# Edge sort ahead of a graph-attention layer: work moved into waits, row lookups summed on TensorE, ScalarE building part of the one-hots of loop two

## The chip, the cores and the metric

The kernel runs on one core of a Trainium2 chip. The metric is the time of one execution on the device in microseconds, lower is better. All times of a profile are counted from its first instruction.

## The reference

A graph-attention layer over 6,250 nodes and 100,000 edges, then a mixture-of-experts layer, both with residuals. Cut to what matters here:

```python
h = layernorm(x)                                   # x: 6250 x 256
feats = einsum('nf,hfo->hno', h, W)                # 4 heads of 64
z = (feats @ a_self)[:, src] + (feats @ a_neigh)[:, dst]
e = where(z > 0, z, 0.2 * z) * edge_weight
alpha = segment_softmax(e, src)                    # over the edges of one src
x = x + relu(segment_sum(alpha * feats[dst], src) + bias)
x = x + layer_norm(top-2 of 8 experts (layernorm(x)) + layernorm(x))
```

The edges come in no order of `src`. The kernel must bring all edges of a group of 32 nodes (a bucket; there are 196) together before it can take the softmax.

## The kernel before

**The sort.** Edges lie in SBUF as 128 partitions by 784 columns. They are sorted by bucket in two passes of a radix sort, by the high digit (13 values) and then by the low one (16 values). Each pass is the same in form. VectorE makes a mask for each digit value (`place_among`, L1217) and counts the ranks; TensorE sums over partitions (`count`, L638) and ScalarE copies the sums out; VectorE works out first rows and adds them (`first_rows`, `pick`), which gives each edge a place; TensorE sums the masked places over the digit values with an identity (`sum_places`, L648); VectorE splits a place into a row and a slot (`split_place`, L1248). `chosen` (L1261) then finds for each row of a block where in DRAM it goes: a compare and multiply over all digit values (a product), and a reduction. Its result, with a little arithmetic, is `put1` or `put2`.

**The two loops.** Then comes a loop over pairs of blocks. Loop one has 56 steps, loop two 60. In a step VectorE (`spread_block`, L1333) builds the slots' marks in PSUM, the one-hots of the rows (14 columns of 128 rows in loop one, 16 of 96 in loop two) and the spread records; TensorE multiplies them (`permute`, L665); ScalarE copies the result into one of four staging buffers (`stage`, L964); GpSimd stores the rows of each block with an indirect DMA, a scatter (L573 and L586), two for each step. In loop one ScalarE builds 3 of the 14 one-hots (`mark_rows`, L983: one Abs for each column, then one Relu over all). A step of loop one takes three VectorE instructions of 0.28, 1.61 and 0.61 us. Scatters of loop two add into four copies of DRAM, so each step waits for the scatters two steps back.

**What shares loop two.** Each of its first 49 steps is a `table_step`: TensorE turns a tile of normalized nodes, permutes the blocks, and projects the tile; ScalarE copies the turned tile, normalizes the next but one, stages the blocks, and copies the projected tile into `table_rows`, which SyncE stores (L498). In SyncE's queue the list of buckets by run (`bucket_of`, L1424, 14 instructions on VectorE) is stored and loaded back (L489 to L493) ahead of these stores. After 49 steps the scores of the nodes are stored in 16-byte pieces (L501).

**The layer norm.** Each tile's sum and squares are taken by ScalarE (`take_stats`, L975), for 16 tiles ahead of loop one and 33 between the loops; then Sqrt on ScalarE, and a reciprocal and its pair on VectorE.

**Waits.** Semaphores are set by hand. On VectorE `step(...)` waits for the instruction itself, `step.mark` only counts it. Instructions of an engine run in the order in which they are written.

Of the kernel before, what the change touches and what calls it, by code (L numbers as in the profile page):

```python
# [9 lines left out]
I32 = mybir.dt.int32  # L10
U32 = mybir.dt.uint32
ALU = mybir.AluOpType
# [3 lines left out]
P = 128  # L16
# [32 lines left out]
ACT_COLS = 3  # L49
# [61 lines left out]
def gnn_ffn(nc, x, src, dst, edge_weight, W, a_self, a_neigh, bias, Wr, br, W1, b1, W2, b2, gamma, beta, out,  # L111
            table, self_scores, sorted_edges, bucket_list):
    with ExitStack() as ctx:
# [60 lines left out]
        run1 = arena[:, 0:SIZE1]  # L174
        delta1 = arena[:, 1456:1456 + SIZE1 + BLOCKS1]
        step1 = arena[:, 3024:3024 + SIZE1 + BLOCKS1]
        picked1 = arena[:, 4592:4592 + SIZE1 + BLOCKS1]
        sum1 = arena[:, 6160:6160 + BLOCKS1]
        put1_i = arena[:, 6272:6272 + 3 * BLOCKS1].bitcast(I32).rearrange("p (k b) -> p k b", k=3)
# [27 lines left out]
        delta2 = arena[:, 0:SIZE2 + BLOCKS2]  # L207
        step2 = arena[:, 2040:2040 + SIZE2 + BLOCKS2]
        picked2 = arena[:, 4080:4080 + SIZE2 + BLOCKS2]
        sum2 = arena[:, 6120:6120 + BLOCKS2]  # L210
# [10 lines left out]
        blank = half(at_slots, ROWS2 * REC2 // P)  # L221
# [47 lines left out]
        squares = w_prod[:, 1, 1, :]  # L269
        reset = w_prod.rearrange("p k a d -> p (k a d)")[:, 0:RUNS // 2].bitcast(BF16)  # L270
        act_rows = sb("act_rows", [P, STEPS1, ACT_COLS])
# [78 lines left out]
        groups_paired = sem("groups_paired")  # L350
        put1_ready = sem("put1_ready")
# [4 lines left out]
        act_marks_built = sem("act_marks_built")  # L356
        block1_summed = sem("block1_summed")
# [94 lines left out]
        def _(sp):  # L452
# [5 lines left out]
            for dram, tile in ((src, row_i), (dst, col_i), (edge_weight, wgt)):  # L458
# [3 lines left out]
            sp.dma_start(parts1.rearrange("(p b) w -> p b w", p=P)[:, 0:BLOCKS2, :],  # L462
                         blank[:, 0:BLOCKS2 * REC1].rearrange("p (b w) -> p b w", w=REC1)).then_inc(parts1_cleared, 16)
# [16 lines left out]
            for n in range(COPIES):  # L480
                sp.dma_start(parts2[n].rearrange("(p r) w -> p (r w)", p=P), blank).then_inc(parts2_cleared, 16)

            for n in range(4):
                sp.wait_ge(scattered1[n], 2 * 16 * STEPS1 // 4)
            sp.dma_start(recs.rearrange("p n k -> p (n k)").rearrange("p (b w) -> p b w", w=REC1),
                         parts1.rearrange("(p b) w -> p b w", p=P)[:, 0:BLOCKS2, :]).then_inc(recs_loaded, 16)

# [7 lines left out]
            with sp.Fori(0, (TILES - 1) // 2) as i:  # L495
                for b in range(2):
                    sp.wait_ge(table_built, 2 * i + b + 1)
                    sp.dma_start(table[bass.ds(i * (2 * P) + b * P, P), :], table_rows[:, b, :]).then_inc(table_stored[b], 16)  # L498
# [42 lines left out]
        def _(pool):  # L541
# [33 lines left out]

            pool.wait_ge(put2_ready, 1)
# [59 lines left out]
        def _(pe):  # L636
# [42 lines left out]
            def permute2(s, b):  # L679
                permute(s, b, BLOCK2_COLS, BLOCK2_ROWS, REC2, spread2_built, block2_summed, block2_staged)  # L680
# [1102 lines left out]
```

## Time and profile before

| | |
|---|---|
| median of 3 runs | 2161.67 us (2159.01 to 2163.38) |
| the profiled execution | 2160.47 us; its span, first to last instruction, 2158.7 us |
| shares of the chain that ended last | GpSimd 27%, TensorE 23%, issue 19%, VectorE 13%, DMA 11% |
| loop one, scatters | 77.75 to 219.22 us |
| loop two, scatters | 321.67 to 543.33 us |
| VectorE in `chosen`: the product (L1265) | 1.85 us in pass one, 2.34 us in pass two |
| VectorE between the loops, last multiply of `pick` | ends at 290.39 us |
| ScalarE busy from 360 to 380 us, in loop two | 9.31 us (a step of that loop takes 3.43) |

An engine's row in a timeline has its start, its duration, the line and the operation, what it writes and reads, how many, and in brackets how long the engine was idle before it and what ended that. Durations of neighbours can overlap a little, since instructions are pipelined; the pitch from start to start is then the cost. "issue" is time in which the engine waited for nothing that the profile shows.

### The profile page before, as it was taken

The numbers are of one execution on the slowest core, as the hardware profiler recorded it, in microseconds if no ns is written. First come the engines' busy times: TensorE is split into PE (matmuls) and PEld (weight loads), VectorE is DVE, ScalarE is ACT, GpSimd is POOL, SyncE is SP. The second block draws the span as 40 slices with busy tenths as digits, with TensorE's granted clock in tenths as the row PEclk, the third lists the DMA queues.
The fourth block names the chain that finished last, engine by engine and source line by source line (L and its number), as shares of the span: only waits on it lengthen the run. The fifth ranks groups of instructions, "written<-read, shape, count | busy, mean of one in ns | idle before, by whom it ended". The sixth has DMA issues, their size and how long they took to land.

```text
span 2158.7 us, 67165 instructions
## 1 busy us (share of the span) xinstructions
PE 1355.4 (63%) x21303; PEld 1010.2 (47%) x21303; DVE 1615.1 (75%) x5141; ACT 1282.3 (59%) x5599; POOL 1180.6 (55%) x1160
## 2 busy tenths in 40 slices
PE   1122226563466677677667766766776467999997
PEld 0111115442355555455555555555555223666666
DVE  7998599997478788787887787877877893444444
ACT  2766274440478787878778788788787223222231
POOL 2477008886677777777777777777777320000000
PEclk9555559995666656765665566567556557999998
DMA  7000003237433333333333333333333001000000
GB/s 254 4 7 6 19 17 50 39 50 20 136 108 106 107 106 107 105 108 106 107 106 107 105 108 106 107 106 107 107 106 108 9 0 44 20 20 19 19 19 22
DMA packets 121269, 157.08 MB, mean 73 GB/s; under 512 B 65333, under 2 KB 91273, under 8 KB 120714
## 3 DMA queue, kind: packets, MB, share of 16 engines
q0 software_dynamic: 59264, 121.41, 22.7%
q1 hardware_dynamic: 61962, 35.16, 6.2%
q8 instruction: 20, 0.33, 0.1%
q14 instruction: 23, 0.19, 0.0%
HBM read 135.72 MB, written 20.77 MB: 72 GB/s over the span
## 4 chain that ended last, share of the span: by engine, by line
POOL 27%; PE 23%; issue 19%; DVE 13%; DMA 11%; ACT 4%; DVEq 1%; ACTq 0%; SPq 0%; POOLq 0%
POOL arena L602 15%; DMA arena<-table,idx 9%; PE psum L890 8%; PE psum L900 8%; POOL parts L586 7%; POOL parts L573 5%; PE psum L807 4%; DVE arena L1508 4%; DMA parts<-arena,put 1%; PE psum L867 1%; ACT w_prod L980 1%; PE psum L770 1%; DVEq L436 1%; ACT X L978 1%; DVE ez L1531 1%
## 5 line engine op out<-in xcount | busy, mean ns | idle before, releaser
L602 POOL DMA_INDIRECT arena<-table,idx x880 | 849.2, 965 | 268.7 <-issue 213.6
L1508 DVE SCALAR_TENSOR_TENSOR arena<-arena,shrink,psum 128x65 f32 x1760 | 491.4, 279 | 65.4 <-DVE arena L1508 2.9
L1088 ACT ACTIVATE arena<-psum,neg_max 128x64 f32<-128x64 f32 x1760 | 385.1, 330 | 125.5 <-DVE mx L1576 125.3
L807 PE MATMUL psum<-arena 64*32 64x65 f32 x14080 | 273.0, 282 | 8.4 <-DVE arena L1508 3.2
L770 PE MATMUL psum<-ident_b,in_bucket 128*128 128x128 bf16 x220 | 54.3, 247 | 343.9 <-DVE ez L1531 338.7
L1068 ACT COPY ss_blocks<-ss_rows 32x4 f32 x1760 | 247.6, 187 | 13.2 <-issue 5.5
L807 PEld LDWEIGHTS psum<-arena 64*32 64x32 f32 x14080 | 215.5, 133 | 43.8 <-issue 16.0
L670 PE MATMUL psum<-arena 128*96 128x64 f16 (+1 forms) x1744 | 91.6, 207 | 214.0 <-DVE arena L1346 149.8
L787 PE MATMUL psum<-ident,arena 128*128 128x128 f32 x880 | 222.0, 404 | 2.2 <-DVE arena L1547 2.2
L795 PE MATMUL psum<-ident,arena 128*128 128x128 f32 x880 | 222.2, 400 | 1.8 <-ACT arena L1088 1.3
L586 POOL DMA_INDIRECT parts<-arena,put x120 | 172.2, 1435 | 63.1 <-issue 34.1
L1341 DVE TENSOR_TENSOR arena<-arena,psum 128x1536 f16<-128x1536 f32 (+3 forms) x116 | 195.1, 1682 | 0.0
L770 PEld LDWEIGHTS psum<-ident_b,in_bucket 128*128 128x128 bf16 x220 | 22.2, 101 | 360.4 <-issue 300.2
L670 PEld LDWEIGHTS psum<-arena 128*96 128x96 f16 (+1 forms) x1744 | 80.3, 123 | 232.1 <-issue 160.2
L890 PE MATMUL psum<-arena 128*128 (+2 forms) x416 | 172.8, 574 | 13.8 <-DMA b_col<-in_L_ffn_b_dram 11.4
L787 PEld LDWEIGHTS psum<-ident,arena 128*128 128x128 f32 x880 | 175.7, 217 | 9.4 <-DVE arena L1547 6.9
L1079 ACT COPY arena<-psum 128x512 f32<-128x512 f32 x220 | 128.4, 584 | 82.3 <-PE psum L795 81.9
L900 PE MATMUL psum<-arena 128*128 128x256 f32 x784 | 172.5, 381 | 0.0
L1531 DVE TENSOR_TENSOR ez<-psum,arena 128x16 f32<-128x16 f32 x220 | 38.4, 175 | 169.3 <-DMA arena<-table,idx 165.4
L900 PEld LDWEIGHTS psum<-arena 128*128 128x128 f32 x784 | 149.9, 191 | 25.3 <-issue 5.3
L795 PEld LDWEIGHTS psum<-ident,arena 128*128 128x128 f32 x880 | 141.1, 197 | 36.5 <-issue 27.8
L1731 DVE TENSOR_TENSOR arena<-arena,psum 128x256 f32<-128x256 f32 x49 | 20.6, 421 | 177.2 <-PE psum L900 177.1
(272 smaller groups left out, 2406.0 us busy)
## 6 DMA issues: line engine op xcount, KB each, us to landing
arena<-table,idx POOLq DMA_INDIRECT x880
table<-arena SPq DMA_DIRECT2D x49, 132.0 KB
X<-in_x_dram SPq DMA_DIRECT2D x1, 6144.0 KB
out_dram<-arena SPq DMA_DIRECT2D x12, 512.0 KB, 2.9
parts<-arena SPq DMA_DIRECT2D x4, 1040.0 KB, 9.6
parts<-arena,put POOLq DMA_INDIRECT x232, 2.7
arena<-parts SPq DMA_DIRECT2D x12, 256.0 KB, 4.8
arena<-in_L_ffn_W_dram SPq DMA_DIRECT2D x4, 512.0 KB, 4.9
```

The lines of the kernel that those rows point to most:

```text
L586: pool.indirect_dma_start(parts2[n % COPIES], bass.IndirectOffsetOnAxis(ap=put2[0:BLOCK2_ROWS, n:n + 1], axis=0), staged[0:BLOCK2_ROWS, s ...
L602: pool.indirect_dma_start(rows_ring[:, c, :], None, table, bass.IndirectOffsetOnAxis(ap=idx[:, c:c + 1], axis=0)).then_inc(rows_gathered[j ...
L670: mm = pe.matmul(bank[(2, 5)[b]][0:rows, c // cols * width:(c // cols + 1) * width], onehot[:, b, c * rows:(c + 1) * rows], spread_recs[:, ...
L787: mm = pe.transpose(bank[b][:, c * P:(c + 1) * P], scores[:, b, c * P:(c + 1) * P], ident[:, :])
L795: mm = pe.transpose(bank[2][:, c * P:(c + 1) * P], probsT[:, b, c * P:(c + 1) * P], ident[:, :])
L807: mm = pe.matmul(bank[3 + 2 * b + e][h * ROWS:(h + 1) * ROWS, c * (F_OUT + 1):(c + 1) * (F_OUT + 1)], probs[at, b, c * P + h * ROWS:c * P ...
L890: mm = pe.matmul(bank[f % 4][:, 0:n], w1[:, f // 4, k, (f % 4) * P:(f % 4 + 1) * P], hnT[:, k, at], start=(k == 0), stop=(k == 1))
L900: mm = pe.matmul(bank[4 + t % 2][:, 0:D], hidden[:, b, f, t * P:(t + 1) * P], w2[:, f // 4, f % 4, :], start=(f == 0), stop=(f == 7))
L1068: act.copy(ss_blocks[c * ROWS:(c + 1) * ROWS, b, e, c * HEADS:(c + 1) * HEADS].unsqueeze(1), ss_rows[c * ROWS:(c + 1) * ROWS, bass.ds(k, 1 ...
L1088: e = act.activation(probsT[:, b, at], bank[b][:, at], ACT.Exp, bias=neg_max[:, LANES * j + 1 + c:LANES * j + 2 + c])
L1341: vec.tensor_tensor(onehot[:, b, 0:own * rows].rearrange("p (c r) -> p c r", r=rows), row[:, 0:own].unsqueeze(2).broadcast_to([P, own, rows]),
L1508: ins = vec.scalar_tensor_tensor(here, here, shrink[:, j % 3, n:n + 1], bank[3 + 2 * (j % 2) + e][:, c * (F_OUT + 1):(c + 1) * (F_OUT + 1) ...
```

## The change

Work is put in another order, and three things are done by another engine.

- Ahead of loop one VectorE extracts the keys alone; the packing of the edges' planes comes after `place_among`. After `pick` the work on runs and groups and the first half of the lookup (`lookup_steps`) come before `split_place`.
- `chosen` is split: `lookup` does the product in pieces of four digit values, and TensorE sums them with 14 or 17 f32 products (`sum_lookup`). The arithmetic for `put1` and `put2` comes after the first step of its loop.
- VectorE takes the statistics of 33 tiles with `bn_stats` while the records are loaded back after loop one. Their terms come after the second `place_among`; the reciprocal of the standard deviation comes before the copy of `base`.
- In loop two ScalarE builds 2 of the 16 one-hots (`mark_rows2`), in each step after it normalizes and before it stages.
- The bucket list is built inside loop two, after step 23, and the work on `reset` moves from step 30 to step 48. SyncE stores 26 tables, then handles the list, then stores the others.
- ScalarE's sums over the weights move behind loop one. The zeroed area is a fifth as large and is read five times by each clearing DMA. Several tiles lie at other addresses.

```diff
-ACT_COLS = 3
+ACT_COLS, ACT_COLS2 = 3, 2
@@ SyncE
+            def store_tables(i): ...
+            with sp.Fori(0, 13) as i:
+                store_tables(i)
             sp.wait_ge(buckets_known, 1)
...
-            with sp.Fori(0, (TILES - 1) // 2) as i:
+            with sp.Fori(13, (TILES - 1) // 2) as i:
+                store_tables(i)
@@ GpSimd
+            pool.wait_ge(lookup2_built, 5)
+            pool.memset(table_rows[:, :, :], 1.0).then_inc(ones_set, 1)
             pool.wait_ge(put2_ready, 1)
-            pool.memset(table_rows[:, :, :], 1.0).then_inc(ones_set, 1)
@@ TensorE
+            def sum_lookup(at, picked, rows, blocks, built, summed):
+                for k in range(rows):
+                    if k % 4 == 0:
+                        pe.wait_ge(built, k // 4 + 1)
+                    mm = pe.matmul(bank[at][:, 0:blocks], ident[:, :], picked[:, k * blocks:(k + 1) * blocks],
+                                   start=(k == 0), stop=(k == rows - 1))
+                mm.then_inc(summed, 1)
+            sum_lookup(3, picked1, HIGHS + 1, BLOCKS1, lookup1_built, lookup1_summed)
...
+            sum_lookup(6, picked2, DIGIT + 1, BLOCKS2, lookup2_built, lookup2_summed)
@@ ScalarE, between the loops
             act.copy(where2...).then_inc(where2_copied, 1)
-            for n in range(EARLY_TILES, TILES):
-                take_stats(n)
+            act.wait_ge(x_terms_ready, 1)
             act.activation(moments[:, 4, :], moments[:, 3, :], ACT.Sqrt, ...).then_inc(std_ready, 1)
@@ ScalarE, loop two
                 copy_xnT(s, r % 2)
                 if not isinstance(s, int) or s + 2 < TILES:
                     normalize(s + 2, r % 2)
+                mark_rows2(s + 1, (r + 1) % 2)
                 stage2(s, r)
                 build_table(...)
@@ VectorE, ahead of loop one
             place_among(mask1, rank1, key1, range(HIGHS), BLOCK1_COLS - 1, columns_counted)
+            (seven instructions that pack the planes, moved from ahead of it)
...
-            split_place(place1_u, ..., places1_summed, ...)
+            vec.wait_ge(places1_masked, 4)
             (run1, delta1, last1, in_group)
+            lookup_steps(delta1, step1, HIGHS, BLOCKS1)
+            split_place(place1_u, ..., places1_summed, ...)
-            chosen(sum1, picked1, first1, delta1, step1, HIGHS, BLOCKS1)
-            (put1 arithmetic)
+            lookup(picked1, first1, step1, HIGHS, BLOCKS1, lookup1_built)
...
+            spread1(0, 0)
+            vec.wait_ge(lookup1_summed, 1)
+            (put1 arithmetic)
+            spread1(1, 1)
@@ VectorE, between the loops
+            for n in range(EARLY_TILES, TILES):
+                step.mark(vec.bn_stats(stats[:, n, :], X[:, n, :]))
...
             vec.tensor_tensor(spread2...).then_inc(block_rows_spread, 1)
+            vec.wait_ge(std_ready, 1)
+            step(vec.reciprocal(moments[:, 4, :], moments[:, 4, :]))
+            vec.tensor_tensor(moments[:, 5, :], ...).then_inc(moments_ready, 1)
             vec.wait_ge(base_ready, 1)
             vec.tensor_copy(base[:, :], bank[3][:, 0:BUCKETS]).then_inc(base_read, 1)
...
+            lookup_steps(delta2, step2, DIGIT, BLOCKS2)
+            split_place(place2_u, ..., places2_summed, ...)
+            lookup(picked2, first2, step2, DIGIT, BLOCKS2, lookup2_built)
@@ VectorE, loop two
+            spread2_step(0, 0)
+            vec.wait_ge(lookup2_summed, 1)
+            vec.tensor_scalar(put2[:, :], bank[6][:, 0:BLOCKS2], ...).then_inc(put2_ready, 1)
+            spread2_step(1, 1)
-            with vec.Fori(1, STEPS2 // 4) as i:
+            with vec.Fori(1, STEPS2 // 5) as i: ...
+            (bucket list, 14 instructions)
+            with vec.Fori(STEPS2 // 5, STEPS2 * 2 // 5) as i: ...
             vec.wait_ge(buckets_loaded, 32)
             (reset)
-            with vec.Fori(STEPS2 // 4, STEPS2 // 2) as i:
+            with vec.Fori(STEPS2 * 2 // 5, STEPS2 // 2) as i:
```

## Rows read from the trace of the kernel before

**Rows 1.** GpSimd's timeline: ends of loop one, start of two, its stall.
```profile
77.75 1.18 POOL L573 DMA_INDIRECT parts<-arena,put  x1 [34.35 <-ACT arena L968]
...
218.26 0.96 POOL L573 DMA_INDIRECT parts<-arena,put  x1 [0.30 <-issue]
...
321.67 1.49 POOL L586 DMA_INDIRECT parts<-arena,put  x1 [13.60 <-ACT arena L968]
...
509.16 1.41 POOL L586 DMA_INDIRECT parts<-arena,put  x1 [12.10 <-ACT arena L968]
```

**Rows 2.** VectorE's timeline ahead of loop one.
```profile
7.31 1.54 DVE L1206 TENSOR_SCALAR arena<-arena 128x784 uint16<-128x784 uint16 x1
...
9.84 0.36 DVE L1210 CAST arena<-arena 128x784 f16<-128x784 uint16 x1
...
13.98 3.63 DVE L1220 TENSOR_SCALAR arena<-arena 128x784 f16<-128x784 f16 x13
...
29.29 0.54 DVE L1290 TENSOR_SCALAR arena<-arena 128x1456 uint16<-128x1456 f16 x1 [5.38 <-ACT arena L927]
...
51.49 0.97 DVE L1252 TENSOR_SCALAR arena<-psum 128x784 uint16<-128x784 f32 x1 [2.08 <-PE psum L655]
...
68.78 2.78 DVE L1266 TENSOR_REDUCE arena<-arena 128x112 f32<-128x1568 f32 x1
```

**Rows 3.** TensorE's timeline between the loops.
```profile
253.34 5.08 PE L726 MATMUL psum<-arena,ones 120*128 120x480 f32 x8 [2.25 <-DVE arena L1396]
```

**Rows 4.** VectorE's timeline: after loop one, and batch statistics late in the span.
```profile
225.19 0.96 DVE L1373 TENSOR_SCALAR arena<-arena 128x960 uint16<-128x960 uint16 x1 [11.07 <-DMA arena<-parts]
...
1748.85 1.06 DVE L1628 BATCH_NORM_STATS2 stats<-X 128x6 f32<-128x256 f32 x3
```

**Rows 5.** Timelines of VectorE and ScalarE around where2, Sqrt and the bucket list.
```profile
260.24 1.16 DVE L1404 TENSOR_SCALAR arena<-arena 128x1920 int32<-128x1920 int32 x1 [0.91 <-ACT arena L1025]
...
306.59 1.28 ACT L1028 ACT_TABLE_LOAD   x1
...
308.26 0.47 DVE L1420 RECIPROCAL moments<-moments 128x49 f32<-128x49 f32 x1 [0.79 <-ACT moments L1028]
...
308.89 0.42 DVE L1424 SCALAR_TENSOR_TENSOR scratch<-base,run_f,ones 128x196 f32<-128x196 f32 x1
...
315.41 0.17 DVE L1426 TENSOR_SCALAR bucket_of_i<-bucket_of 128x14 int32<-128x14 f32 x1
```

**Rows 6.** VectorE's timeline ahead of loop two.
```profile
292.45 1.16 DVE L1252 TENSOR_SCALAR arena<-psum 128x960 uint16<-128x960 f32 x1 [2.06 <-PE psum L655]
...
303.30 3.85 DVE L1266 TENSOR_REDUCE arena<-arena 128x120 f32<-128x2040 f32 x1
```

**Rows 7.** ScalarE's groups by line, 75 to 210 us: count, busy us, mean ns, idle before.
```profile
L988 ACT ACTIVATE arena<-iota_f,act_rows 128x128 f16<-128x128 f32 x163 | 53.6, 391 | 4.3 <-issue 4.0
L992 ACT ACTIVATE arena<-arena,ones 128x384 f16<-128x384 f16 x54 | 33.2, 614 | 1.8
```

**Rows 8.** VectorE's timeline in loop two: the one-hots, four steps apart.
```profile
326.22 1.75 DVE L1341 TENSOR_TENSOR arena<-arena,psum 128x1536 f16<-128x1536 f32 x1
...
339.83 1.75 DVE L1341 TENSOR_TENSOR arena<-arena,psum 128x1536 f16<-128x1536 f32 x1
```

**Rows 9.** Timelines of VectorE and GpSimd: the work on reset, and early gathers.
```profile
417.52 1.98 DVE L1448 TENSOR_TENSOR arena<-arena 128x1759 f32<-128x1759 int32 x1
...
417.74 3.04 POOL L586 DMA_INDIRECT parts<-arena,put  x1 [0.30 <-issue]
421.09 2.83 POOL L586 DMA_INDIRECT parts<-arena,put  x1 [0.30 <-issue]
...
428.85 1.41 POOL L586 DMA_INDIRECT parts<-arena,put  x1 [1.50 <-DMA parts<-arena,put]
...
568.66 0.96 POOL L602 DMA_INDIRECT arena<-table,idx  x1 [0.32 <-issue]
...
568.95 0.69 DVE L1547 TENSOR_TENSOR arena<-arena,ez 128x512 f32<-128x512 f32 x1
```

More of the change, by code:

```diff
@@ L220, in gnn_ffn @@
         staged = half(at_slots + 3328, 4 * 2 * REC2).rearrange("p (b n) -> p b n", b=4)
-        blank = half(at_slots, ROWS2 * REC2 // P)
+        BLANKS = 5
+        blank = half(at_low + 7232, ROWS2 * REC2 // P // BLANKS)
+        assert ROWS2 * REC2 % (P * BLANKS) == 0 and BLOCKS2 * REC1 % BLANKS == 0
         loaded = half(at_low, COPIES * 8 * 8 * REC2).rearrange("p (a t n k) -> p a t n k", a=COPIES, t=8, k=PLANES)
@@ L486, in _, with store_tables @@
                          parts1.rearrange("(p b) w -> p b w", p=P)[:, 0:BLOCKS2, :]).then_inc(recs_loaded, 16)
+            def store_tables(i):
+                for b in range(2):
+                    sp.wait_ge(table_built, 2 * i + b + 1)
+                    sp.dma_start(table[bass.ds(i * (2 * P) + b * P, P), :], table_rows[:, b, :]).then_inc(table_stored[b], 16)
+            with sp.Fori(0, 13) as i:
+                store_tables(i)
             sp.wait_ge(buckets_known, 1)
@@ L1047, in _ @@
                     table_step(4 * i + r, r)
+                step.restart()
             for s in range(TILES // 4 * 4 - 4, TILES):
@@ L1433, in spread2_step @@
                 spread_block(s, b, cols, BLOCK2_ROWS, BLOCK2_SLOTS, row2[:, at], slot2[:, at], recs[:, at, :],
-                             spread2_built)
+                             spread2_built, ACT_COLS2)
             set_iota()
-            for s in range(2):
-                spread2_step(s, s)
+            spread2_step(0, 0)
+            vec.wait_ge(lookup2_summed, 1)
+            vec.tensor_scalar(put2[:, :], bank[6][:, 0:BLOCKS2], pid_f[:, 0:1], None, ALU.add).then_inc(put2_ready, 1)
+            spread2_step(1, 1)
             step.restart()
-            with vec.Fori(1, STEPS2 // 4) as i:
+            with vec.Fori(1, STEPS2 // 5) as i:
+                for b in range(2):
+                    spread2_step(2 * i + b, b)
+                step.restart()
+            vec.wait_ge(base_read, 1)
+            for j in range(LIST):
+                step(vec.scalar_tensor_tensor(scratch[:, :], base[:, :], run_f[:, j:j + 1], ones[:, 0:BUCKETS],
+                                              ALU.is_le, ALU.mult, accum_out=bucket_of[:, j:j + 1]))
+            vec.tensor_scalar(bucket_of_i[:, :], bucket_of[:, :], -1.0, None, ALU.add).then_inc(buckets_known, 1)
+            step.restart()
+            with vec.Fori(STEPS2 // 5, STEPS2 * 2 // 5) as i:
                 for b in range(2):
```

184 lines of the change are left out of this document (103 added, 81 removed).

## The prediction

> **What bounds the kernel now.** I read the page's chain first, then the timelines of each engine up to 580 us; the diff touches nothing later. Two loops of indirect stores (scatters) order the edges, and in both the chain runs on GpSimd. In loop one the first and last of its 112 scatters begin at 77.75 and 218.26 us, a pitch of 1.266 us. In loop two 120 begin with the one at 321.67; an undisturbed one costs 1.41 us and 0.30 of issue, 1.71 in all, so its step of two scatters is 3.43 us [rows 1]. Late in that loop GpSimd stalls once for 12.10 us [rows 1], while the score table is stored in small pieces; the change leaves that.
>
> So what can be won lies ahead of loop one, between the loops, and in the other stalls of loop two; there VectorE is the path. A shorter VectorE step in a loop is worth nothing by itself.
>
> **Ahead of loop one.** The keys are needed first. Before, nine instructions lie between the load (7.31) and the first mask (13.98), 6.67 us; now only the extraction (1.54) and the cast (0.36) do, with their waits 1.95: **4.7 won**. The other seven, some 4.8 us, go behind the ranks, where VectorE waits 5.38 us for TensorE's counts and ScalarE's copy [rows 2]; were that cover gone, the 4.7 would be lost again. The smaller blank area readies the constants sooner, but the masks wait for the edges' tails, which aren't loaded earlier: nothing. ScalarE's 16 early statistics now come ahead of the sums over the weights, and still end before the row numbers are there.
>
> The wait of 2.08 us for the summed places is filled by work that came after it anyway: **2.1 won**. The reduction of 2.78 us goes to TensorE: **2.8 won** [rows 2]. Cutting the product into four costs 0.2. The put arithmetic (four small operations, 0.9) moves behind the first step. So the first step ends 4.7+2.1+2.8+0.9-0.2 = 10.3 us sooner.
>
> What is late next is the sum on TensorE: 14 f32 products with the identity, 112 columns, two passes each. The nearest row is four f32 products of 480 columns, eight passes in 5.08 us, also after a pause of TensorE [rows 3]: 0.64 us a pass. By columns alone 28 passes are 28x0.64x112/480 = 4.2 us; if short passes don't hide their weights, twice that, 8.4. I take 5.3, nearer the first, and 0.8 for the product ahead of them. VectorE covers 5.1 (the product 2.0, two small ones 0.6, the first step 2.4), so it waits 1.0 (0 to 4). Queued behind that wait are the put arithmetic, for which GpSimd waits, and the second step. GpSimd starts some 2.9 us after the end of the first step, where it was 2.1: 9.5 won. The next two steps reach it late by 0.7 more, since VectorE was held 2 us between first and second and is no faster than GpSimd here. **8.8 us** at the end of loop one.
>
> **Between the loops.** VectorE idles 11.07 us until the records are back; 33 batch statistics fill it. Three of them back to back take 1.06 us, each 0.41, so the pitch is 0.33 and 33 take 10.8 [rows 4]. VectorE wins only 8.2 of the 8.8, so the gap is 10.5: **-0.4** (0 to -3, should each cost its full 0.41). ScalarE is freed of these 33 tiles, but was in the way only for 0.79 us [rows 5].
>
> One move goes against the change. The wait for the standard deviation now stands ahead of VectorE's copy of base and of everything after it, and ScalarE issues Sqrt after its copy of where2. Before, VectorE went on with where2 at 260.24 us. Now ScalarE first does the table load (1.28) and Sqrt; in the old place the reciprocal followed 1.67 us after the load's start [rows 5]. So: load at 260.10, reciprocal 261.77, its pair done 262.40, base copied 0.30 later, where2 taken up at 262.70: **-2.5 us** (-1 to -3.9). All the work up to the places, and TensorE's sum of them, is queued behind it. The Trainium skill (ScalarE: Activation LUTs, Table sets: the hidden batching unit) puts a table load at about 2.7 us. The row has 1.28; by the page's figure the term would be -3.9.
>
> From the last multiply (it ends 2.06 ahead of 292.45, at 290.39) to the first scatter are 31.28 us. Gone: the wait for the places 2.06, the reduction 3.9, the put numbers 0.3, the old wait and its pair 1.4, the bucket list with its end 6.6 (from 308.89), two of 16 one-hots, 2/16 of 1.75 less overlap, 0.2: 14.5 [rows 5, 6, 8]. Added: the product in five 0.25, row numbers 0.15, a wait for the multiply 0.05. Then the first scatter hangs on a new chain: TensorE sums 17 products (6.1 us from the first piece, 4.8 to 9), turns tile 0, ScalarE copies and normalizes, builds its marks for the next step and only then stages. I add these up to 4.25 us after the step's end, where it was 2.63: -1.6. Together **+12.4**.
>
> The marks: a difference and a ramp cost 0.39 and 0.61 us in loop one [rows 7]; differences follow each other at 0.30. Two of 96 rows and a ramp of 192 in place of 384 are about 0.66+0.45 = 1.1. ScalarE's 1.6 us of work in a step of loop two become 2.7, under 3.43.
>
> **Loop two.** VectorE's four steps from 326.22 to 339.83 give 3.40 each [rows 8]; less the two one-hots it is 3.19. GpSimd stays at 3.43, so VectorE's lead grows 0.23 us a step: 1.7 at step 2, 6.8 at step 24. There the bucket list is put in, 14x0.47 and its end, 6.7 us: just covered; uncovered it would cost GpSimd 6.7. The work on reset, now at step 48, takes 5.4 of a lead of 5.6 or more. Before, that work cost GpSimd 1.63+1.42 in two long scatters and 1.2 (1.50 less the issue) behind them: 4.25 [rows 9].
>
> Two effects meet there, lead and a held start. The scatter at 417.74 begins while VectorE works on two SBUF inputs (417.52 to 419.50), and is longer by 1.63: what was left of that instruction, 1.76, less 0.13. But the gather at 568.66 had such an instruction begin 0.29 after its start, 0.69 long, and kept its 0.96 us [rows 9]. So it seems that only a start is held. The list's 14 instructions have two SBUF inputs as well, but are 0.42 long and leave gaps: four starts held for 0.25 make 1.0 us. Reset again costs 2.5 (0 to 3.5). Together 3.5 against 4.25: **+0.8** (-5 to +4). The Trainium skill (GPSIMD Engine Reference, Key points) says that GpSimd contends for SBUF with VectorE instructions of two SBUF inputs, without saying that a start alone is held. By that rule taken whole the list costs 14x0.42 = 5.9 in place of 1.0.
>
> The stores of the table are split in SyncE's queue: after 26 of them it waits for the list, stores and reloads it. VectorE writes the list at step 24, so SyncE finds it ready, and ScalarE needs the next table buffer two steps (6.9 us) later. On GpSimd's queue the memset of ones now stands ahead of the wait for put2, under TensorE's sum: hidden. The small additions for the statistics lie in VectorE's wait for the group totals.
>
> **Sum.** 8.8-0.4-2.5+12.4+0.8 = 19.1 us. The profiled execution took 2160.47 us (span 2158.7); it becomes 2141.4. The median of the runs is 1.2 above it: **2142.6 us**.
>
> **Rivals.**
> 1. The list closes GpSimd's way for its whole length: 4.9 dearer, 2147.5. For it the stretched scatters, against it the gather that wasn't. Chance 0.12.
> 2. TensorE's sums run at their upper bounds, 3 us each, and the steps after them start late by 1 to 3: 2149 to 2152. For it the pause ahead of each. 0.11.
> 3. Nothing new waits: Sqrt's wait covered after all, no start held, sums covered: 2137. 0.08.
> 4. The gain is not passed on: the list's DMAs delay scatters, or the late stall grows by what is won; within 0.2% of 2161.7. 0.06.
> 5. The other side: ScalarE becomes loop two's pace. The place is the table step; the price is 49 times what its step exceeds 3.43 us. It decides from 0.39 above, 3.82, which takes marks of 2.2 us in place of 1.1; there the gain is gone, at marks of 2.6 the time is about 2180. Against it are rows 7, by which even loop one's larger set takes 1.6. 0.05.
> The forecast itself (2138 to 2147) has 0.56.
>
> About 0.2% (4.3 us) is what runs of this kernel can tell from none. Faster: 0.56+0.12+0.11+0.08 = 0.87; within: 0.07 (rival 4 and a share of faults not thought of); slower 0.06. The range 2136 to 2152 leaves out rivals 4 and 5 and the tails.
>
> **What would show it.** First scatter of loop one near 68 us, last near 209.5; records used near 217; VectorE standing 1.6 us for Sqrt before it takes up where2; first scatter of loop two near 303; at the list no gap of GpSimd above 1 us; the stall of 12 us still there; from the edge phase on only a shift. A scatter pitch above 1.71, or ScalarE without idle time in loop two, would make it wrong.

## The result and the profile after

The changed kernel takes 2136.35 us (median of four runs, 2135.62 to 2139.45), the kernel before 2161.28 beside it. The ratio is 0.9889, with a 95% interval of 0.9877 to 0.9901: 1.1% faster. The forecast was 2142.6, in a range of 2136 to 2152, so the time lies 0.35 us inside the range's lower end. The profiled execution took 2139.45 us with a span of 2137.7; before it was 2160.47 and 2158.7, so the profiled pair differs by 21.0 where the forecast's sum had 19.1.

GpSimd's timeline of the changed kernel: both loops' first scatters, loop one's last, the late stall with a new one behind it, and the first gather of the edge phase.

```profile
69.35 1.18 POOL L590 DMA_INDIRECT parts<-arena,put  x1 [26.29 <-DVE put L1407]
...
210.17 0.96 POOL L590 DMA_INDIRECT parts<-arena,put  x1 [0.31 <-issue]
...
305.43 1.49 POOL L604 DMA_INDIRECT parts<-arena,put  x1 [6.42 <-ACT arena L987]
...
491.30 1.41 POOL L604 DMA_INDIRECT parts<-arena,put  x1 [11.80 <-ACT arena L987]
...
506.79 1.41 POOL L604 DMA_INDIRECT parts<-arena,put  x1 [2.09 <-ACT arena L987]
...
543.41 1.04 POOL L620 DMA_INDIRECT arena<-table,idx  x1 [0.93 <-POOL idx L615]
```

Against [rows 1] the first scatter of loop one comes 8.4 us sooner, the last 8.1, and the first of loop two 16.2. The first gather stood at 558.46 before, so 15.1 us are won there. The other 5.9 us of the profiled pair come from code that is the same in both kernels.

VectorE's timeline of the changed kernel: the keys, the wait for ScalarE that the moved packing filled, the put arithmetic, the statistics and the records; then the reciprocal, base and where2; the put numbers of loop two, and the one-hots four steps apart.

```profile
7.61 1.54 DVE L1247 TENSOR_SCALAR arena<-arena 128x784 uint16<-128x784 uint16 x1 [3.13 <-DMA arena<-in_edge_weight_dram]
...
24.91 0.54 DVE L1335 TENSOR_SCALAR arena<-arena 128x1456 uint16<-128x1456 f16 x1 [0.43 <-ACT arena L956]
...
67.89 0.33 DVE L1404 TENSOR_SCALAR arena<-psum,pid_f 128x112 int32<-128x112 f32 x1 [2.09 <-PE psum L687]
...
207.27 10.87 DVE L1420 BATCH_NORM_STATS2 stats<-X 128x6 f32<-128x256 f32 x33
218.06 0.95 DVE L1424 TENSOR_SCALAR arena<-arena 128x960 uint16<-128x960 uint16 x1
...
256.04 0.47 DVE L1463 RECIPROCAL moments<-moments 128x49 f32<-128x49 f32 x1 [9.91 <-ACT moments L1062]
...
256.94 1.15 DVE L1469 TENSOR_SCALAR arena<-arena 128x1920 int32<-128x1920 int32 x1
...
302.07 0.34 DVE L1499 TENSOR_SCALAR put<-psum,pid_f 128x120 int32<-128x120 f32 x1 [0.40 <-PE psum L687]
...
305.90 1.55 DVE L1384 TENSOR_TENSOR arena<-arena,psum 128x1344 f16<-128x1344 f32 x1
...
318.72 1.55 DVE L1384 TENSOR_TENSOR arena<-arena,psum 128x1344 f16<-128x1344 f32 x1
```

The wait of 5.38 us in [rows 2] is down to 0.43, and VectorE's idle time of 11.07 us in [rows 4] is filled: the statistics end where the records' use begins. The one-hots of four steps give 3.20 us a step, where [rows 8] had 3.40. The new wait of 2.09 us at L1404 is TensorE's sum.

TensorE's timeline: the sum of the first lookup, and the sum of where2. ScalarE's: its copy of where2, then the table load and the root.

```profile
61.53 6.32 PE L687 MATMUL psum<-arena,ident 128*128 128x112 f32 x28
...
246.18 6.38 PE L755 MATMUL psum<-arena,ones 120*128 120x480 f32 x8 [2.25 <-DVE arena L1458]
...
252.59 1.76 ACT L1059 CAST arena<-psum 128x1920 int32<-128x1920 f32 x1 [10.40 <-PE psum L755]
254.37 1.28 ACT L1062 ACT_TABLE_LOAD   x1
255.67 0.34 ACT L1062 ACTIVATE moments<-moments,eps 128x49 f32<-128x49 f32 x1
```

The eight products of L755 are the same instructions as in [rows 3], behind the same pause of 2.25 us, and take 6.38 us where they took 5.08.

### The profile page after: what moved, and what is told of

It is laid out like the page before. It is cut to its first block, busy times and chain, and to the rows that moved or that the text cites. A ratio compares the mean times of both kernels' runs of the same rounds, so it can differ in the third digit from the quotient of the medians.

```text
span 2137.7 us, 67530 instructions
## 1 busy us (share of the span) xinstructions
PE 1372.3 (64%) x21365; PEld 1026.9 (48%) x21365; DVE 1612.0 (75%) x5186; ACT 1298.1 (61%) x5614; POOL 1172.5 (55%) x1160
## 4 chain that ended last, share of the span: by engine, by line
PE 28%; issue 22%; DVE 20%; POOL 14%; DMA 11%; DVEq 3%; ACT 1%; SPq 0%; POOLq 0%; ACTq 0%
POOL arena L620 12%; DMA arena<-table,idx 10%; PE psum L919 8%; PE psum L929 8%; DVE arena L1581 6%; PE psum L836 4%; PE psum L698 3%; DVE arena L1389 2%; DVEq L445 2%; POOL parts L604 1%; DMA parts<-arena,put 1%; PE psum L723 1%; PE psum L799 1%; DVE ez L1604 1%; DVE arena L1279 1%
## 5 line engine op out<-in xcount | busy, mean ns | idle before, releaser
L604 POOL DMA_INDIRECT parts<-arena,put x120 | 170.9, 1425 | 57.1 <-issue 32.9
L1384 DVE TENSOR_TENSOR arena<-arena,psum 128x1344 f16<-128x1344 f32 (+3 forms) x116 | 183.2, 1579 | 0.0
L929 PEld LDWEIGHTS psum<-arena 128*128 128x128 f32 x784 | 148.9, 190 | 24.9 <-issue 5.3
```

The lines of the kernel that those rows point to most:

```text
L604: pool.indirect_dma_start(parts2[n % COPIES], bass.IndirectOffsetOnAxis(ap=put2[0:BLOCK2_ROWS, n:n + 1], axis=0), staged[0:BLOCK2_ROWS, s ...
L929: mm = pe.matmul(bank[4 + t % 2][:, 0:D], hidden[:, b, f, t * P:(t + 1) * P], w2[:, f // 4, f % 4, :], start=(f == 0), stop=(f == 7))
L1384: vec.tensor_tensor(onehot[:, b, 0:own * rows].rearrange("p (c r) -> p c r", r=rows), row[:, 0:own].unsqueeze(2).broadcast_to([P, own, rows]),
```

## The experiments

Milestones of one execution each, in us: where loop one's first and last scatter, loop two's first scatter and the first gather begin, the length from first to last gather, and the rest from there to the end.

```
kernel           L1 first  L1 last  L2 first  1st gather  gathers  rest    span
before               77.75   218.26    321.67      558.46   1116.1  484.2  2158.7
before_again         78.07   218.43    322.14      560.78   1115.4  483.3  2159.4
changed              69.35   210.17    305.43      543.41   1114.1  480.2  2137.7
after_again          68.35   209.44    303.71      540.97   1115.7  479.7  2136.4
sqrt_early           67.92   208.78    301.70      540.59   1114.1  480.6  2135.2
no_marks2            68.36   209.54    302.24      548.56   1111.1  479.8  2139.5
list_before          69.08   209.91    310.75      545.58   1110.6  478.9  2135.1
sums_on_vector       71.26   211.65    309.34      545.40   1112.6  480.2  2138.2
keys_late            73.48   214.28    308.99      544.93   1114.4  479.2  2138.6
stats_on_act         67.80   208.62    305.71      542.07   1111.6  480.6  2134.2
marks5               67.72   208.55    303.57      553.40   1114.4  480.3  2148.1
scores_spread        68.26   209.32    303.36      531.31   1116.0  478.9  2126.2
best1                69.17   210.07    303.80      532.24   1110.3  480.6  2123.1
best2                68.90   209.74    303.45      528.71   1110.6  480.5  2119.8
```

The ten profiles with an unaltered front begin loop one at 67.72 to 69.35, mean 68.5, so one execution's milestone is good to about 0.8 us. Below, stretches are compared rather than ends: from L1 last to L2 first ("between") the changed kernel takes 95.3 and 94.3, and from L2 first to its last scatter ("loop two") 220.2 and 220.1; before it was 103.4 and 103.7, and 220.2 and 220.5.

**Both kernels once more.** No edit.

> The changed kernel once more, unaltered, for a second profile. In the first one the changed parts gave 15.1 us by the first gather behind loop two (558.46 to 543.41) and 21.0 at the end, so 6 us came from code that is the same in both. If those 6 us hang on where the granted clock's changes fall, milestones up to the first gather repeat within 0.5 us, and what is won behind it comes out different by some microseconds. Rival: a constant gain, so that the stretch behind the first gather repeats within 0.5 us as well.

> The kernel before once more, unaltered, for a second profile. Behind the first gather the first profile of before took 1600.2 us, those of five changed kernels 1589.5 to 1595.4, in code that is the same in all. Theory: this is a phase that differs from execution to execution (which gathers are held by a VectorE operation, when the clock comes to full), so the second profile's 116.0 us per 80 gathers and its end may come out up to 6 us otherwise, while its milestones up to the first gather (558.5) repeat within 1.5 us. Rival: it is a property of the kernel before, and 1600 repeats within 1 us.

(The 116.0 in the second is a slip: 80 gathers of before take 101.5 us.) after_again has a median of 2137.80 us (ratio to before 0.9895, 0.9879 to 0.9912). Both expectations missed by half: the milestones up to the first gather did not repeat within 0.5 and 1.5 us (543.41 and 540.97; 558.46 and 560.78), and the stretch behind it did within 1.1 and 1.6 us. The two pairs of profiles together: first gather 17.4 us sooner (15.1 and 19.8 in the one and the other pairing), the gathers 0.8 shorter, the rest 3.8 shorter, the span 22.0. So the gap in unchanged code is 4.6 us and not a chance of one profile, and most of it lies behind the last gather.

There it has two sources. The first is the stage in which 49 tiles of tokens are turned, ScalarE's line L1137 before and L1178 after. ScalarE's groups by line from 1750 to 1795 us before and from 1733 to 1776 us after read: count, busy us, mean ns, idle before.

```profile
L1137 ACT ACTIVATE arena<-psum 128x128 f32 (+1 forms) x49 | 13.6, 277 | 19.5 <-PE psum L867 19.3
```

```profile
L1178 ACT ACTIVATE arena<-psum 128x128 f32 (+1 forms) x49 | 13.6, 277 | 17.1 <-PE psum L896 16.8
```

ScalarE waits 2.4 us less for TensorE. From its first to its last instruction the stage takes 35.3 us in both profiles of before and 32.9 to 33.0 in all twelve of changed kernels, at a mean granted clock of 0.50 to 0.55 in both groups. So 2.4 of the 3.8 come with the change, in a stage that the diff doesn't touch; what in the change brings them no run separates. The second is the long matmul stage. Windows of before, then of the changed kernel: stretch, length, busy time and count of PE, PEld, DVE, ACT, POOL, granted clock, DMA share, GB/s.

```profile
1806.30:2127.00 320.70, 318.31 (x1113) 209.04 (x1112) 138.08 (x400) 99.28 (x136) 0.00 (x0) 1.00 0.05 17
2127.10:2130.40 3.30, 3.30 (x11) 2.76 (x11) 3.20 (x10) 2.07 (x4) 0.00 (x0) 0.50 0.46 159
2130.60:2150.90 20.30, 15.98 (x75) 13.72 (x73) 10.91 (x32) 0.30 (x1) 0.00 (x0) 1.00 0.02 8
```

```profile
1788.10:2129.30 341.20, 335.14 (x1194) 224.05 (x1192) 151.93 (x440) 99.95 (x139) 0.00 (x0) 1.00 0.05 17
```

TensorE's clock comes to its full 2.4 GHz in this stage, and in the changed kernel it stays there for 341 us, until TensorE is done. In the kernel before it falls to 1.2 GHz for 3.4 us, some 32 us ahead of the end, while TensorE is busy. Counted back from the end, the same instructions lie within 0.1 us of each other up to 14.6 us in both kernels, and ahead of the break they lie 1.7 us further back in the kernel before: the break costs half its length. The two sources make 4.1 us, 0.3 more than the 3.8; what gives the 0.3 back is not placed. best1 and stats_on_act have the break too. Why it comes in some executions is open.

**sqrt_early: the root ahead of the copy.**

```
-            act.wait_ge(block_rows_summed, 1)
-            act.copy(where2.rearrange("p (m n) -> p m n", m=4), psum[:, 4:8, 0:4 * BLOCKS2]).then_inc(where2_copied, 1)
             act.wait_ge(x_terms_ready, 1)
...
             act.activation(moments[:, 4, :], moments[:, 3, :], ACT.Sqrt, bias=eps[:, 0:1], scale=1.0 / D).then_inc(std_ready, 1)
+            act.wait_ge(block_rows_summed, 1)
+            act.copy(where2.rearrange("p (m n) -> p m n", m=4), psum[:, 4:8, 0:4 * BLOCKS2]).then_inc(where2_copied, 1)
```

> ScalarE takes the square root (and its table load) before its copy of the block rows instead of behind it; nothing else differs. Theory: VectorE's stand for the root before L1469 is work on the path, so where2's use begins near 254.4 instead of 256.9 and everything behind comes 2.5 us sooner: 2.5 us faster, about 2133.9 against 2136.4. Rival: the copy of the block rows is itself late then (it waits for TensorE's slow sum), or VectorE then waits for something else of the same length; under 0.5 us won, 2136.

Measured: 2137.71 us (ratio 0.9896, 0.9879 to 0.9912), no gain. Yet the wait went as expected. Timelines of ScalarE and VectorE in sqrt_early:

```profile
240.20 1.28 ACT L1060 ACT_TABLE_LOAD   x1
...
250.32 1.76 ACT L1062 CAST arena<-psum 128x1920 int32<-128x1920 f32 x1 [8.49 <-PE psum L755]
...
252.11 1.16 DVE L1469 TENSOR_SCALAR arena<-arena 128x1920 int32<-128x1920 int32 x1 [0.91 <-ACT arena L1062]
...
298.34 0.34 DVE L1499 TENSOR_SCALAR put<-psum,pid_f 128x120 int32<-128x120 f32 x1 [1.50 <-PE psum L687]
```

The root is done 8.5 us before the copy starts, and VectorE takes up where2 1.83 us behind TensorE's sum (244.16+6.12), where the changed kernel takes 4.38 (246.18+6.38 to 256.94): 2.55 won. It doesn't all arrive. TensorE's sum of the second lookup, in after_again and in sqrt_early, each with the window over it:

```profile
294.68 5.63 PE L687 MATMUL psum<-arena,ident 128*128 128x120 f32 x34 [6.22 <-DVE arena L1302]
...
294.60:300.40 5.80, 5.72 (x38) 5.72 (x38) 5.44 (x10) 2.08 (x5) 0.54 (x1) 0.71 0.01 3
```

```profile
291.50 6.80 PE L687 MATMUL psum<-arena,ident 128*128 128x120 f32 x34 [6.70 <-DVE arena L1302]
...
291.50:298.30 6.80, 6.79 (x36) 6.80 (x37) 5.31 (x8) 2.07 (x5) 0.54 (x1) 0.57 0.01 2
```

Starting sooner, the same 34 passes met a mean granted clock of 0.57 instead of 0.71 and took 1.2 us longer, and VectorE waited 1.50 for them instead of 0.33. "Between" is 92.9 against 94.3 in after_again, and in loop two a new stall of 2.07 appears, at 397.39, which makes it 221.6; no run shows where that stall comes from. So the step of the prediction is shown, and the gain was given back: 1.2 in the slower sum, 1.4 in loop two.

**no_marks2 and marks5: 0 and 5 of 16 one-hots on ScalarE in loop two.**

```
-ACT_COLS, ACT_COLS2 = 3, 2
+ACT_COLS, ACT_COLS2 = 3, 5
```

(for 0, mark_rows2, its waits and act_rows2 are taken out)

> ScalarE builds none of loop two's one-hots, VectorE all 16. Theory: VectorE's step goes back from 3.20 to about 3.40 us, it gains almost nothing on GpSimd's 3.43 per step, and the bucket list (6.7 us on VectorE at step 24) is no longer covered: GpSimd waits about 5 us there, and about 3 more for the reset; ScalarE's chain before the first scatter is about 1 us shorter. Sum: 6 to 8 us slower than the changed kernel, 2143. Rival: the late stall of 11.5 us at GpSimd, which is ScalarE's lateness, shrinks as ScalarE has 1.1 us less per step, and takes 2 or 3 us off: 2139 to 2141.

> ScalarE builds 5 of 16 one-hots in loop two instead of 2; all else as changed. Theory: ScalarE's step, about 3.0 us of work with two (idle 0.2 to 0.7 in 3.43), grows by 3 of 0.32 and by the longer Relu (some 0.3 to 0.5) to 4.2, above GpSimd's 3.43, while tables are built (49 steps): GpSimd waits for ScalarE every step once the lead is spent, 0.3 to 0.8 per step, 15 to 38 us, less the late stall of 11, which then is covered: first gather near 550 to 570 against 541 to 543. Rival: ScalarE's idle time in a step is larger than these rows show, since it waits for the engines beside it, and five cost under 5 us.

Without marks: 2137.61 us (ratio 0.9893, 0.9877 to 0.9910). Between falls by 2.1, to 92.7; loop two grows by 7.6 to 227.7. The stall behind the list is now 5.81 (6.11 less the issue of 0.30) where the changed kernel has 0.96. The late stall did not shrink, as the rival had it: GpSimd stands 2.98, 7.16 and 5.53 us there, where the changed kernel has 11.80 and 2.09. The theory's 6 to 8 stand as 5.5 at the end of loop two, but the time doesn't show them, 2137.61 beside 2137.80 in after_again; the gathers took 3.8 us less (below). With five, 2149.80 us in one run. ScalarE's timeline, one staging to the next, and GpSimd's, four steps apart:

```profile
331.75 0.26 ACT L987 CAST arena<-psum 96x128 f16<-96x128 f32 x1 [0.19 <-ACT arena L1011]
...
333.05 1.44 ACT L1007 ACTIVATE arena<-iota_f,act_rows 128x96 f16<-128x96 f32 x5
334.52 0.69 ACT L1011 ACTIVATE arena<-arena,ones 128x480 f16<-128x480 f16 x1
335.38 0.26 ACT L987 CAST arena<-psum 96x128 f16<-96x128 f32 x1 [0.17 <-ACT arena L1011]
```

```profile
332.29 1.41 POOL L604 DMA_INDIRECT parts<-arena,put  x1 [0.81 <-ACT arena L987]
...
347.08 1.41 POOL L604 DMA_INDIRECT parts<-arena,put  x1 [0.79 <-ACT arena L987]
```

ScalarE is the pace: its step is 3.63 with under 0.2 us idle, and GpSimd's 3.70 ((347.08-332.29)/4). Rival 5's price, 49 times what is above 3.43, makes 13.2; loop two grew by 12.2 to 232.4. Two marks (1.1 us) stay well below that point; this is where the other side begins. The expectation's step of 4.2 was too long: five differences take 1.44 together, 0.29 each.

**list_before: the bucket list ahead of loop two.** Its 14 operations and bucket_of_i stand in front of set_iota() again.

> The bucket list is computed ahead of loop two again, as in the kernel before, all else as changed. Theory: its 14 operations of 0.47 us lie on VectorE between the last multiply and the first step, so the first scatter of loop two comes 6.6 us later (near 312), and loop two is 1.4 us shorter, without the held starts (0.3) and the run-out lead (1.1): 5.2 us slower, 2141.6. Rival: behind the last multiply it is ScalarE and not VectorE that sets the first scatter, so part of the 6.6 is hidden: the first scatter near 309, 2 us slower, 2138.

2137.05 us (ratio 0.9891, 0.9875 to 0.9908). Between grows by 6.1 to 100.8 (from the last multiply on by 5.6), where the list with its end takes 6.6, so the rest hides little of it. Loop two shrinks by 2.9 to 217.3: the held starts of the list and the run-out lead go, and the second late stall falls from 2.09 to 0.65. Inside the loop the list costs 2.9 instead of 6.1; the move wins 3.2 by the end of loop two. The time doesn't show it: 5.2 us slower was expected, and it is level with the 2137.80 of after_again, as the gathers took 4.3 us less and the rest 1.0.

**sums_on_vector: both lookups reduced on VectorE.**

```
-            sum_lookup(3, picked1, HIGHS + 1, BLOCKS1, lookup1_built, lookup1_summed)
...
-            sum_lookup(6, picked2, DIGIT + 1, BLOCKS2, lookup2_built, lookup2_summed)
...
+            step(vec.tensor_reduce(sum1, picked1.rearrange("p (k b) -> p b k", b=BLOCKS1), AX_X, ALU.add))
...
+            step(vec.tensor_reduce(sum2, picked2.rearrange("p (k b) -> p b k", b=BLOCKS2), AX_X, ALU.add))
```

> VectorE reduces both row lookups itself again, TensorE sums neither. Theory: at loop one the reduction (2.8 us) takes the place of a wait of 2.1 for TensorE and of TensorE's short sums, so the first scatter comes 0.7 us later at most (69 to 70); at loop two VectorE's reduction of 3 to 4 us is back between the products and put, where TensorE's sum, done beside the products, costs 0.4: first scatter of loop two 3 to 4.5 us later in all, counted from the last of loop one. Rival: TensorE's sums were never late, and VectorE's reductions give no more than 1 us in all, since ScalarE's staging, not put, releases the first scatters.

2139.93 us in one run. The first scatter of loop one comes at 71.26, 2.8 behind the mean of 68.5, the last 2.2 behind: more than the 0.7 at most that was expected. In this edit put and its arithmetic stand ahead of the first step, which the expectation left out. Between grows by 2.9, just under the 3 to 4.5 expected, and loop two is 2.4 shorter. At its end 2.4 us are lost (527.11 against 525.62 and 523.83). TensorE's sums are worth that much, not the 6.7 us of reductions that they remove.

**keys_late: the seven packing operations ahead of the masks.**

> The packing of planes stands ahead of the masks again (seven VectorE operations, 4.7 us), all else as changed. Theory: VectorE is the path from the keys to the first scatter, and the wait for places that the packing filled comes back in part: first scatter of loop one 4.3 to 4.7 us later (near 73.5), and everything up to the first gather by the same. Rival: the ranks' sums on TensorE and ScalarE's copies set the path, and it costs under 3.

2140.28 us in one run. First scatter at 73.48, 5.0 behind the mean, and 4.9 at the last of loop one: the step is shown, all on the path. It doesn't all last: loop two is 1.5 shorter (218.7), and the first gather comes 2.7 later, not the 4.3 to 4.7 expected.

**stats_on_act: the 33 tiles' statistics on ScalarE.**

```
+            for n in range(EARLY_TILES, TILES):
+                take_stats(n)
...
-            for n in range(EARLY_TILES, TILES):
-                step.mark(vec.bn_stats(stats[:, n, :], X[:, n, :]))
```

> The statistics of the 33 later tiles are ScalarE's again, as in the kernel before, and VectorE's reciprocal and product stand behind the second step's work of loop two; all else as changed. Theory: ScalarE had them done late between the loops, so from the last scatter of loop one to the first of loop two it takes 2 to 5 us longer than the 94.3 to 95.3 of the changed kernel, although VectorE's stand for the root (2.5 us) goes; VectorE idles some 10 us again until the records are back. Rival: since VectorE's path loses the 2.5 and ScalarE has slack, it comes out 2 us shorter, and moving the statistics bought nothing.

2135.92 us in one run. Between is 97.1, 2.3 longer, the lower end. VectorE now waits 3.23 us for the root inside loop two's first steps. Moving the statistics is worth 2.3 us net up to the first scatter of loop two and 1.6 up to its last, both counted from the last scatter of loop one. The time, one run, is no slower than the changed kernel's.

**scores_spread: where the late stall comes from.** This one is about what the change left. In after_again ScalarE's staging and SyncE's queue read:

```profile
488.86 0.26 ACT L987 CAST arena<-psum 96x128 f16<-96x128 f32 x1 [9.94 <-DMA parts<-arena,put]
```

```profile
470.90 0.43 SPq L518 DMA_DIRECT2D self_scores<-ss_nodes  x1
488.62 11.73 SPq L521 DMA_DIRECT2D ss_rows<-self_scores  x4
```

GpSimd waits for ScalarE, but ScalarE waits for old scatters to land, and they do so as the store of the scores ends (470.90 to 488.62, 17.7 us).

```
                     sp.dma_start(table[bass.ds(i * (2 * P) + b * P, P), :], table_rows[:, b, :]).then_inc(table_stored[b], 16)
+                    sp.dma_start(self_scores[bass.ds(i * (2 * P) + b * P, P), :].unsqueeze(1),
+                                 ss_nodes[:, bass.ds(2 * i + b, 1), :]).then_inc(ss_stored, 16)
...
-            sp.dma_start(self_scores.rearrange("(t p) h -> p t h", p=P), ss_nodes[:, :, :]).then_inc(ss_stored, 16)
```

> The self scores are stored tile by tile (49 stores of 2 KB, each behind its tile's table store) instead of in one store of 98 KB at the end, issued at 470.9 us; all else as changed. Theory: the one long stall of loop two (11.7 us ahead of the scatter at 489.5) is ScalarE's staging waiting for scatters to land, and they land late because that store of 6272 pieces of 16 bytes holds the DMA engines for 17.7 us; spread, it is hidden: stall under 2 us, first gather 9 to 11 us sooner, near 531; in the end 7 to 11 us faster, 2127 to 2131. Rival A: the small pieces slow the scatters all through the loop (128 pieces per step), and the step goes from 3.43 to 3.6, giving back 8. Rival B: the loads of the scores, now ahead by 15 us, hold the engines instead, and the stall only moves.

2131.69 us (ratio 0.9855, 0.9839 to 0.9872), just above the 2127 to 2131 expected; profiled span 2126.2. Of the late stall 0.78 us is left, at 478.16: loop two takes 210.8, 9.4 less, and the first gather comes at 531.31. The cause is shown, and neither rival came: the pitch stays 1.71, and the loads from 472 us on hold nothing long. What is new is a stall of 2.42 at 402.83, behind the bucket list's broadcast load.

**best1 and best2: put together.**

```
-            step(vec.tensor_scalar(reset[:, later], starts[:, later], -LEAST, LEAST, ALU.mult, ALU.add))
-            step(vec.scalar_tensor_tensor(reset[:, later], starts[:, later], -FLOOR, reset[:, later], ALU.mult, ALU.add))
+            step(vec.tensor_scalar(reset[:, later], starts[:, later], LEAST, -FLOOR, ALU.mult, ALU.add))
...
+            for part in range(4):
+                quarter = slice(part * P // 4, (part + 1) * P // 4)
+                sp.dma_start(bucket_all[quarter, :], run_list.partition_broadcast(P // 4)).then_inc(buckets_loaded, 16)
+                store_tables(13 + part)
```

> Three edits together: self scores stored tile by tile (2126.2 us of span by itself against 2136.4 and 2137.7), the square root ahead of the copy of the block rows, and the reset row in two VectorE operations instead of three (is_equal times -3e38 plus 5e29, so the one of 1.99 us that reads two operands from SBUF goes). Theory: first scatter of loop two 1.3 to 2.3 us sooner than in the spread kernel (303.4, from last scatter of loop one 94.0 to 92.4), loop two 1.4 shorter by the held start that goes, first gather near 528 against 531.3: 2124 to 2129 by the median. Rival: the sooner start is lost inside loop two, as in the kernel with the early root alone (loop two 221.6 against 220.2), and only the held start is won: first gather near 530.

> The three edits of the kernel before this one, and the broadcast load of the bucket list (896 KB) in four parts of 32 partitions, each behind it two tables' stores. Theory: with the scores spread, GpSimd stood 2.42 us at 402.8 because ScalarE waited 2.94 us for a table store that landed 5 us late, behind that load; in parts it holds no store long enough and this stall goes: 2.1 us less than the kernel with three edits, first gather near 526, median 2122 to 2127. Rival: the load needs the DMA engines for the same time anyway, or four parts make four small stalls: within 0.5 us of the kernel with three edits.

best1: 2123.25 us (ratio 0.9823, 0.9810 to 0.9837). best2: 2121.70 us (ratio 0.9820, 0.9806 to 0.9833), 1.8% faster than the kernel before and clear of the changed kernel's interval. But the rival of best1 was right up to the first gather: from the last scatter of loop one it takes 322.2 us, the spread kernel 322.0. Between is 93.7 against 94.0, since TensorE's sum took 6.87 again, and loop two 210.4 against 210.8. The shorter reset did its part, the starts that it holds cost 1.0 us instead of 2.9, but GpSimd's other stalls of over 0.5 us in the loop grew from 3.2 to 5.1 in sum, 0.3 of issue taken off each. Its lower time in the profile is the gathers, 1110.3 against 1116.0. best2 takes 319.0 to the first gather, 3.2 less. At the place of the bucket list's load best1 stands 2.5 us (stalls of 2.01 and 1.05) and best2 0.8 (1.11, at 401.64), so the load in parts is worth 1.7 us there; the other 1.5 are spread over the loop, and over one profile of each they can be chance.

**What the gathers take.** Their 880 instructions are the same everywhere, yet last 1110.3 to 1116.1. In the middle of the phase one gather in 24 is longer. VectorE's and GpSimd's timelines, first in after_again, then in no_marks2:

```profile
763.32 0.68 DVE L1620 TENSOR_TENSOR arena<-arena,ez 128x512 f32<-128x512 f32 x1
...
763.70 1.13 POOL L620 DMA_INDIRECT arena<-table,idx  x1 [0.30 <-issue]
```

```profile
770.16 0.68 DVE L1612 TENSOR_TENSOR arena<-arena,ez 128x512 f32<-128x512 f32 x1
...
770.62 1.05 POOL L620 DMA_INDIRECT arena<-table,idx  x1 [0.30 <-issue]
```

The gather starts while VectorE's product of two SBUF inputs has 0.30 us left and is held 0.17; or it has 0.22 left and is held 0.09. Over 0.98 us last 40 of the 880 gathers in after_again, 1.149 us on the mean, and 36 in no_marks2, 1.052 on the mean; the mean of the others is 0.956 in both. That makes 4.3 of the 4.5 us between the two. Which alignment an execution gets was neither forecast nor set here, and it hides differences of 3 us made upstream.

## Why the prediction was right, and where it was off

**Ahead of loop one, 8.8.** Measured 8.1 and, in the second pair, 9.0. The keys are right (keys_late: 5.0 for 4.7). TensorE's sum took 6.32 us in the first profile against the 5.3 taken, so VectorE waited 2.09 and not 1.0, inside its range of 0 to 4. The 0.64 us a pass came from a row at a mean clock of 0.68; here the clock was 0.51. But 5.3 was not a bad size: in the eleven profiles that have this sum it takes 4.93 to 6.32, 5.57 in after_again.

**The statistics, -0.4.** Thirty-three took 10.87 for 10.8. Their cover was 1 us thinner: VectorE left loop one at 207.3, 6.8 sooner and not 8.2, so the records' use gained 7.1 where 8.4 was forecast.

**The wait for the root, -2.5.** 2.55, shown by sqrt_early. The Trainium skill (ScalarE: Activation LUTs, Table sets: the hidden batching unit) has some 2.7 us for a table load; the rows before and after both have 1.28, with the root right behind it (255.67), and the measurement decides. Missing from the sum was L755: 1.1 to 1.3 us dearer than in [rows 3], in all twelve profiles of changed kernels 6.0 to 6.4 at a clock near 0.55, in both profiles of before 5.1 and 5.2 near 0.67.

**From the last multiply to the first scatter, +12.4.** It was 31.28 and 31.30 and is 18.35 and 18.27: +13.0. Right in sum and in the new chain over ScalarE: the marks took 0.65+0.46, forecast 1.1. List_before confirms the list's 6.6 as 5.6 to 6.1, and sums_on_vector 2.9 net for TensorE's sum.

**Loop two, +0.8.** It was 220.2 and 220.5 and is 220.2 and 220.1, so +0.2, by other parts than forecast. Three rows, the scatter behind the list and two at the reset, and VectorE's work under them:

```profile
392.54 1.41 POOL L604 DMA_INDIRECT parts<-arena,put  x1 [1.26 <-ACT arena L987]
...
461.03 1.63 POOL L604 DMA_INDIRECT parts<-arena,put  x1 [0.30 <-ACT arena L987]
462.97 2.83 POOL L604 DMA_INDIRECT parts<-arena,put  x1 [0.31 <-issue]
```

```profile
459.40 1.99 DVE L1521 TENSOR_TENSOR arena<-arena 128x1759 f32<-128x1759 int32 x1
461.42 1.08 DVE L1522 TENSOR_SCALAR w_prod<-arena 128x1759 bf16<-128x1759 f32 x1
462.53 1.99 DVE L1523 SCALAR_TENSOR_TENSOR w_prod<-arena,w_prod 128x1759 bf16<-128x1759 f32 x1
```

The list held starts for 0.3 us, not 1.0, but the lead ran out behind it, 1.0 (1.26 less the issue) where it was to be just covered. The reset cost 1.6, not 2.5: a scatter that began at 461.03 met 0.36 of an instruction and was held 0.22, the next met 1.55 and was held 1.42. These 2.9 us are 1.4 less than the 4.25 of before; a second late stall (1.8) took that back. Rule and rows agree: of what is left of a VectorE instruction with two SBUF inputs when a scatter starts, all but 0.13 is added. Rival 1 falls by it, the list's whole length of 5.9 wasn't paid. The Trainium skill (GPSIMD Engine Reference, Key points) names the contention; that it is the start alone that is held is what these rows add.

**Only a shift from the edge phase on.** This step failed: 4.6 us on the mean of two pairs come from there, 2.4 of them from the turning of 49 tiles and 1.7 from a clock that doesn't fall to half near the end, less 0.3 that is not placed, and 0.8 from the gathers. They more than made up for the 1.7 by which the changed part fell short of 19.1 (17.4): 22.0 in all, 2.9 over the sum. The other 3.3 of the 6.2 by which the median is under the forecast are the spread of single executions: the profiled one, at 2139.45, is the slowest of its four. That the first medians differ by 24.9 us and the profiled pair by 21.0 is part of it; beside after_again they differ by 21.4. So the range held with 0.35 us to spare, and that it held is in part luck: the mechanism is right ahead of the first gather, the gain behind it was not forecast, and two of the four runs lie under 2136.1. Rivals 1 to 4 did not happen. Rival 3 has the nearest number, 2137, but not its conditions: the root cost 2.55 us, and starts were held. Rival 5 has its place and price confirmed by marks5.

## What to carry to other kernels

Follow a stall through the engine named to what that engine waits for: the 12 us laid to ScalarE were the landing of scatters behind one store of small pieces, and sending it tile by tile won more (9.4 us in loop two) than any part of this change that was tested alone. A gain upstream is to be read at milestones, over two executions, since unchanged code behind it can return or swallow 3 to 5 us: the 880 gathers take 1110.3 to 1116.1 us in fourteen profiles. Filling a wait with independent work won what was forecast where VectorE was the path, and lost 2.5 us where the filler brought a wait of its own ahead of the path.

## What was not expected of the hardware

The same TensorE instructions cost 1.2 us more or less from profile to profile, and the mean granted clock over them goes with it: eight products of 480 columns 5.08 us at 0.68 to 6.43 at 0.54, 34 passes of 120 columns 5.48 at 0.72 to 6.87 at 0.57. In the four profiles in which VectorE doesn't wait for the root ahead of where2 (sqrt_early, best1, best2, stats_on_act) the 34 passes took 6.80 to 6.87, in the seven others 5.48 to 5.73. For the 28 passes of the first lookup there is no such order, 4.93 us in marks5 and 6.32 in the changed kernel, behind the same instructions:

```profile
61.28 4.93 PE L687 MATMUL psum<-arena,ident 128*128 128x112 f32 x28
```

The first scatter of loop one follows them, at 67.72 in the one and 69.35 in the other, which is the spread of the milestones above. A store of 98 KB in pieces of 16 bytes took 17.7 us and kept scatters from landing for about 10; 49 stores of 2 KB with the same pieces left no such stall.
